# Keys and split queries of the attention's first unit made beside the last batch of the sums

## What was changed

The keys' and queries' buffers of the attention (`kk`, `q`) are now allocated outside both functions; `kk` also serves as the sums' own key buffer. In the last batch of the sums each tile from 6 to 11 runs one of the six key steps, with the mean as one plain float32 matmul in place of two fp32r ones on halves. The last batch's own keys and its two query heads move to earlier tiles. The queries of batch 0 are split there too. The attention's opening loses its key steps, and its rows of context are rounded between its first scores.

```diff
-        SQUARE_AT, MEAN_AT, ROOT_AT = 1, 2, 3
+        SQUARE_AT, MEAN_AT, ROOT_AT = 1, 2, {False: 3, True: 2}
+        FIRST_KEYS_AT, NK = 6, 2 * KC
+        def queries_at(i, last, t, after):
+            return [(n, 2 * i + n) for n in range(2) if t - after == ((0, 3) if last else (4, 8))[n]]
+        def keys_at(i, last, t):
+            c, n = divmod(t, TPC)
+            if last:
+                return {0: [(i, 1, 0)], 2: [(i, 1, 1)], 3: [(i, 2, 0)], 5: [(i, 2, 1)]}.get(t, [])
 ...
 # sums, TensorE
+            def key_project(n):
+                if n == 0:
+                    pe.wait_ge(proj_free, NH + 1)
+                    pe.wait_ge(ks_lo, 4 * B * KC)
+                wait(pe, k_full, n - 1)
+                c, y = n // 2, slice(n % 2 * HD, (n % 2 + 1) * HD)
+                for d in range(DC):
+                    last = mm3(nc, (proj, keys_ps)[n % 2][:, 0:CH], wk0[0][:, d, y], wk0[1][:, d, y],
+                               ct[0][:, c, d, :], ct[1][:, c, d, :], d == 0, d == DC - 1)
+                last.then_inc(kproj_done, 1)
+            def key_mean(n):
+                pe.wait_ge(ksq_done, n + 1)
+                wait(pe, kmean_free, n)
+                nc.tensor.matmul(mean[:, 0:CH], mean_mat[:].bitcast(F32), work[:, n % 2, :],
+                                 start=True, stop=True).then_inc(kmean_done, 1)
 # in step(), after values, features, add, keys:
+                    if last and t > FIRST_KEYS_AT:
+                        key_mean(t - FIRST_KEYS_AT - 1)
+                    if last and t >= FIRST_KEYS_AT:
+                        key_project(t - FIRST_KEYS_AT)
 ...
             add(B - 1, NG - 1)
+            key_mean(NK - 1)
             turn(B - 1)
 # ScalarE: key_root(t - 7), key_square(t - 6); VectorE, before read_blocks:
+            def key_normalise(n):
+                dve.wait_ge(krs_done, n + 1)
+                nc.vector.tensor_tensor(work[:, n % 2, :], (proj, keys_ps)[n % 2][:, 0:CH], work[:, n % 2, :],
+                                        ALU.mult).then_inc(k_full, 1)
+                dve.wait_ge(k_full, n + 1)
+                nc.vector.tensor_copy(kk[:, n // 2, n % 2, :], work[:, n % 2, :]).then_inc(k_hi, 1)
+                    if last and t in (7, 8):
+                        split_first_queries(t - 7)
             run_peeled(dve, step)
+            key_normalise(NK - 1)
             read_blocks(B - 1)
 ...
 # attention: the opening is gone from TensorE, ScalarE, VectorE and GpSimd
-            for part, i in SEQ:
-                key_step(0, 0, part, i)
             batch(0, True, False)
 # attention, VectorE, scores()
+        FIRST_ROWS = ((), range(0, 3), range(3, 6), range(6, KT))
                     nc.vector.tensor_reduce(nmx[:, j:j + 1], mn[:, j, :], AX, ALU.min).then_inc(nmx_done, 1)
+                    if u == 0 and not before:
+                        for t in FIRST_ROWS[j]:
+                            split_n(b, t)
```

More of the change, by code:

```diff
@@ L220, in sums_and_queries @@
         mean_mat = p.sb("mean_mat", [128, 128], F32R)
-        work = p.sb("work", [128, 2, NTOK])
+        work = p.sb("work", [128, 2, CH])
         sq = [p.sb(f"sq{i}", [128, 2, NTOK], F32R) for i in range(2)]
@@ L261, in one, with split_at @@
             return slice(n, n + 1) if isinstance(n, int) else bass.ds(n, 1)
[L263 to L272, removed]
+        def split_at(i, last, t):
+            c, n = divmod(t, TPC)
+            if n != 1 or (last and c > 0):
+                return []
+            return [(i, c + 2)] if c + 2 < KC else [(i + 1, c + 2 - KC)]
+        def queries_at(i, last, t, after):
+            return [(n, 2 * i + n) for n in range(2) if t - after == ((0, 3) if last else (4, 8))[n]]
+        def keys_at(i, last, t):
+            c, n = divmod(t, TPC)
+            if last:
+                return {0: [(i, 1, 0)], 2: [(i, 1, 1)], 3: [(i, 2, 0)], 5: [(i, 2, 1)]}.get(t, [])
+            if n not in (0, 2):
+                return []
+            return [(i, c + 1, n // 2)] if c + 1 < KC else [(i + 1, 0, n // 2)]
         def run_peeled(eng, step):
@@ L409, in mean_square @@
                 last.then_inc(mean_done, 1)
-            def step(i, first, last):
[L412 to L429, removed]
+            def key_project(n):
[8 more added lines that the diff above has]
+                last.then_inc(kproj_done, 1)
@@ new lines, in key_mean @@
+            def key_mean(n):
[3 more added lines that the diff above has]
+                                 start=True, stop=True).then_inc(kmean_done, 1)
+            def step(i, first, last):
+                for t in range(KT):
+                    values(i, t)
+                    features(i, t)
+                    if t % GROUP == GROUP - 1:
+                        if t >= GROUP:
+                            add(i, t // GROUP - 1)
+                        elif not first:
+                            add(i - 1, NG - 1)
+                    for which in keys_at(i, last, t):
+                        keys(*which)
+                    if t == 4 and not first:
+                        turn(i - 1)
+                    if last and t > FIRST_KEYS_AT:
+                        key_mean(t - FIRST_KEYS_AT - 1)
+                    if last and t >= FIRST_KEYS_AT:
+                        key_project(t - FIRST_KEYS_AT)
+                    for k, h in queries_at(i, last, t, MEAN_AT):
+                        mean_square(h, k)
+                    for k, h in queries_at(i, last, t, 0):
+                        project(h, k, i)
@@ L474, in square @@
                 wait(act, proj_done, h + 1)
[L475 removed]
+                nc.scalar.activation(work[:, k, 0:NTOK], proj[:, 0:NTOK], ACT.Square, bias=zero[:, 0:1]).then_inc(sq_done, 1)
             def root(h, k):
                 wait(act, mean_done, h + 1)
[L480 removed]
+                nc.scalar.activation(work[:, k, 0:NTOK], mean[:, 0:NTOK], ACT.Ln, bias=eps[:, 0:1]).then_inc(mean_free, 1)
@@ L481, in root @@
                 wait(act, mean_free, h + 2)
-                nc.scalar.activation(work[:, k, :], work[:, k, :], ACT.Exp, scale=-0.5, bias=zero[:, 0:1])\
+                nc.scalar.activation(work[:, k, 0:NTOK], work[:, k, 0:NTOK], ACT.Exp, scale=-0.5, bias=zero[:, 0:1])\
                     .then_inc(rs_done, 1)
-            def step(i, first, last):
[L486 to L509, removed]
@@ new lines, in split_a, with key_square, key_root @@
+            def split_a(w, n):
+                act.wait_ge(a_loaded, 16 * (n + 1))
+                nc.scalar.activation(w[0][:], raw_a[:], ACT.Copy).then_inc(a_hi, 1)
+            def key_square(n):
+                act.wait_ge(kproj_done, n + 1)
+                wait(act, k_lo, n - 1)
+                nc.scalar.activation(work[:, n % 2, :], (proj, keys_ps)[n % 2][:, 0:CH], ACT.Square,
+                                     bias=zero[:, 0:1]).then_inc(ksq_done, 1)
+            def key_root(n):
+                act.wait_ge(kmean_done, n + 1)
+                nc.scalar.activation(work[:, n % 2, :], mean[:, 0:CH], ACT.Ln, bias=eps[:, 0:1]).then_inc(kmean_free, 1)
+                act.wait_ge(kmean_free, n + 1)
+                nc.scalar.activation(work[:, n % 2, :], work[:, n % 2, :], ACT.Exp, scale=-0.5, bias=zero[:, 0:1])\
+                    .then_inc(krs_done, 1)
@@ new lines, in step @@
+            def step(i, first, last):
+                for t in range(KT):
+                    if t % GROUP == 0:
+                        wait(act, sums_done, NG * i + t // GROUP - 1)
+                    wait(act, feat_done, 2 * (i * KT + t) + 1)
+                    nc.scalar.activation(kp[:, t % RING, 0:512], feat[0:KP, 0, :], ACT.Relu,
+                                         bias=zero[0:KP, 0:1]).then_inc(kp_low, 1)
+                    if t == 3 and not first:
+                        take_sums(i - 1)
+                    for which in keys_at(i, last, t):
+                        keys(*which)
+                    if last and t > FIRST_KEYS_AT:
+                        key_root(t - FIRST_KEYS_AT - 1)
+                    if last and t >= FIRST_KEYS_AT:
+                        key_square(t - FIRST_KEYS_AT)
+                    for k, h in queries_at(i, last, t, SQUARE_AT):
+                        square(h, k)
+                    for k, h in queries_at(i, last, t, ROOT_AT[last]):
+                        root(h, k)
+                    for which in split_at(i, last, t):
+                        split(*which)
+                    if first and t == 1:
+                        split_heads(0)
+                    if not last and t == KT - 1:
+                        split_heads(i + 1)
+                    if first and t == 3:
+                        split_a(wk0, 0)
+                    if first and t == 6:
+                        act.wait_ge(a_lo, 1)
+                        nc.scalar.dma_start(raw_a[:], a["wv0"].rearrange("(c p) n -> p c n", p=128)).then_inc(a_loaded, 16)
+                    if first and t == 10:
+                        split_a(wv0, 1)
```

(103 more changed lines are left out.)

41 lines of the change are left out of this document (23 added, 18 removed).

## What the kernel has to compute

```python
# layer 0
q = rms_norm((layernorm(x) @ Wq).reshape(B, S, 16, 128), q_norm_w)
k = rms_norm((ctx @ Wk).reshape(B, 1500, 4, 128), k_norm_w)
scores = einsum('bqhd,bkhd->bhqk', q, repeat(k, 4)) * 128 ** -0.5
out = einsum('bhqk,bkhd->bqhd', softmax(scores), repeat(ctx @ Wv, 4)) @ Wo
# layer 1, linear attention: 16 heads of 16, 64 features
k_prime = relu(einsum('bhnd,fd->bhnf', heads(ctx @ Wk.T + bk), Wkf)) * mask
kv, k_sum = einsum('bhnf,bhne->bhfe', k_prime, v), k_prime.sum(axis=2)
```

## The kernel as it stood

| what | value |
|---|---|
| profiled execution | 1340.9 us, its span 1339.2 us |
| TensorE (PE) busy | 1208.7 us, 90% of the span |
| VectorE (DVE), ScalarE (ACT), GpSimd (POOL) busy | 888.2, 735.8, 538.3 us |
| the attention's roots' first pass (L914, ACT, 128x500, x96) | mean 678 ns |
| its splitting of the keys (L1103, POOL, 128x500, x96) | mean 1349 ns |

### Profiler output for the unedited kernel

The page is one execution under the profiler, slowest core; times in us unless marked ns, Lnnn a source line. Parts: engine busy times, 40 slices in busy tenths (PEclk is TensorE's granted clock), DMA queues, the critical chain, the costliest instruction groups (busy, mean ns, idle before and its releaser), DMA issues. The chain is left out here.

```text
span 1339.2 us, 27117 instructions
## 1 busy us (share of the span) xinstructions
PE 1208.7 (90%) x9559; PEld 1042.2 (78%) x9559; DVE 888.2 (66%) x1860; ACT 735.8 (55%) x1263; POOL 538.3 (40%) x560
## 2 busy tenths in 40 slices
PE   6999999999679999999999999999999587967797
PEld 4888888888548888788887888878888485845686
DVE  5655666656377877878778788787776675343533
ACT  4655655555347667566675666657665214422542
POOL 2332332323055363653536535364352333521452
PEclk9999999999879999999999999999999797978799
DMA  5111111110021111011110101100000420005000
GB/s 167 41 41 54 38 54 31 39 38 1 26 69 46 47 47 47 16 36 41 46 46 18 41 33 46 46 21 25 0 1 1 147 92 1 1 9 207 1 1 14
DMA packets 38747, 56.04 MB, mean 42 GB/s; under 512 B 3058, under 2 KB 37154, under 8 KB 38178
## 3 DMA queue, kind: packets, MB, share of 16 engines
q1 hardware_dynamic: 38146, 54.75, 12.9%
q10 hardware_dynamic: 544, 0.52, 0.1%
HBM read 54.81 MB, written 0.46 MB: 41 GB/s over the span
## 5 line engine op out<-in xcount | busy, mean ns | idle before, releaser
L1098 POOL TENSOR_TENSOR att_sq<-att_work,att_sq 128x500 fp32r<-128x500 f32 x96 | 127.2, 1325 | 185.5 <-DVE att_sq L996 185.5
L1103 POOL TENSOR_TENSOR att_k<-att_work,att_k 128x500 fp32r<-128x500 f32 x96 | 129.5, 1349 | 159.5 <-DVE att_k L1004 159.5
L101 PE MATMUL att_csum<-att_pT,att_cn 125*128 125x448 f32 x384 | 155.0, 404 | 1.4 <-DVE att_pT L1042 0.4
L920 ACT ACTIVATE att_pr<-att_pr,att_nmx 112x1500 f32<-112x1500 f32 (+1 forms) x96 | 108.6, 1131 | 67.6 <-DVE att_nmx L1033 67.6
L103 PE MATMUL att_csum<-att_pT,att_cn 125*128 125x448 f32 x384 | 140.0, 365 | 0.0
L102 PE MATMUL att_csum<-att_pT,att_cn 125*128 125x448 f32 x384 | 139.4, 363 | 0.0
L1042 DVE TENSOR_TENSOR att_pT<-att_ring,att_pT 125x448 fp32r<-125x448 f32 x192 | 118.2, 616 | 22.5 <-ACT att_pT L936 22.3
L545 DVE SCALAR_TENSOR_TENSOR kvs_ks<-kvs_keys_ps,kvs_bk,kvs_ks 64x500 fp32r<-64x500 f32 x96 | 70.9, 738 | 88.4 <-ACT kvs_ks L457 86.9
L350 PE MATMUL kvs_feat<-kvs_f,kvs_ks 128*125 128x256 f32 x768 | 114.0, 285 | 13.0 <-DVE kvs_kp L600 11.3
L1030 DVE TENSOR_SCALAR_CACHE_REDUCE att_pr<-att_ring 112x500 f32<-112x500 f32 x192 | 120.6, 674 | 4.0 <-PE att_ring L103 2.3
L851 PEld LDWEIGHTS att_ring<-all_ident,att_pr 112*125 112x125 f32 x768 | 110.2, 189 | 14.1 <-ACT att_pr L920 2.2
(11 more groups left out here) (258 smaller groups left out, 3259.9 us busy)
## 6 DMA issues: line engine op xcount, KB each, us to landing
attention_raw_t<-in_ctxT SPq DMA_DIRECT2D x45, 500.0 KB, 3.9
att_raw_n<-in_ctx SPq DMA_DIRECT2D x16, 750.0 KB
w_gate<-in_gate SPq DMA_DIRECT2D x1, 2112.0 KB, 9.4
w_up<-in_up SPq DMA_DIRECT2D x1, 2112.0 KB, 14.1
kvs_raw_q<-in_wq SPq DMA_DIRECT2D x8, 256.0 KB, 3.6
wo_raw<-in_wo SPq DMA_DIRECT2D x4, 512.0 KB, 6.6
w_down<-in_down SPq DMA_DIRECT2D x1, 2048.0 KB, 18.5
w_gate<-in_gate SPq DMA_DIRECT2D x1, 1760.0 KB, 13.7
```

The source lines that it names most:

```text
L101: nc.tensor.matmul(out, w_lo, x_hi, start=start, stop=False, skip_group_check=True)
L920: nc.scalar.activation(pr[:, j, keys], pr[:, j, keys], ACT.Exp, scale=-1.0, bias=nmx[:, j:j + 1], accum_out=z[:, 4 * u + j, c:c + 1]).then ...
L1098: nc.gpsimd.tensor_tensor(sq[1][:, i % 2, :], work[:, i % 2, :], sq[0][:, i % 2, :].bitcast(F32), ALU.subtract).then_inc(sq_lo, 1)
L1103: nc.gpsimd.tensor_tensor(k[1][x], work[:, i % 2, :], k[0][x].bitcast(F32), ALU.subtract).then_inc(k_lo, 1)
```

## Timing with the edit

Run time stayed within half a per cent, down by 0.47%.

The changed kernel takes 1334.15 us (median of 20 runs; the kernel before 1341.26 in as many). The ratio is 0.9953, with a 95% interval of 0.9942 to 0.9963: about 6.3 us faster, within 2%; the medians differ by 7.1 us. One run of the kernel before took 1535.13 us and is left out of the ratio. The forecast was 1328.6 us with a range from 1318 to 1338: the time lies in the range, and the gain by the ratio is just under half of the 13.2 us forecast.

What follows compares the result with a forecast made beforehand. TensorE was taken to bound the sums and latency the attention's opening; -31.7 + 12 + 2.5 + 4 = -13.2 us gave 1328.6 us, 1.0% less, range 1318 to 1338.

Steps and rivals of the forecast that it cites:

- 31.7 us go with the opening: Attention's opening, first projection to first scores: bound by latency, its six key steps move out, -31.7 us.
- The last batch gets 12 us longer, as TensorE is its limit: Tiles 6 to 11 of the sums' last batch: six key steps cost 12.6 us, less about 0.6 idle, +12 us.
- The last key step adds 2.5 us at the barrier: Before the blocks are read: the last step's root, product and rounding do not hide, +2.5 us.
- The steps hide on ScalarE and VectorE, one a tile: Last batch of the sums: squares, roots, products and query splits need less than a tile's 4 to 5 us.
- the rival by which each tile waits 3 us: Last batch: mean and next projection wait in six tiles, adding 18 us, giving 1347 us; no chance of its own.
- The scores and their maxima take 15 us in place of 11, as they meet a wait that the slow opening hid: +4 us: Attention's first scores: VectorE waits for the untransposed context's first half, possibly a fallen clock behind it, +4 us.
- After the opening nothing changes: Attention behind its opening: no change, as loads go in order and the transposed load lands before its first split.

Runs made afterwards that it cites:

- the rows loaded ahead: The changed kernel, with batch 0's untransposed context loaded beside the sums' last batch into a buffer shared by both phases; roundings stay; 1333.60 us, ratio 0.9944.
- all rows behind the scores: On top of the kernel with the late rows, context rows 0 to 5 are rounded behind the fourth group of scores, none between groups; 1327.44 us, ratio 0.9890.
- the kernel with the late rows: The changed kernel, with batch 0's context rows 6 to 11 rounded and split one a tile in the first unit, from tile 1; 1330.36 us, ratio 0.9928.

## Looking back

### Why the gain was half of the forecast

The main cause of what was measured: taking the six key steps out of the attention's opening brings the first scores 19.05 us forward, but from there to the fourth context product (the probabilities times a tile of context rows) the kernel now needs 33.3 us in place of 21.9. Of these 11.3 us, 10.2 come back when the context rows are out of the way. Each of these twelve "rows" is a tile of 125; it must be loaded, rounded on VectorE and subtracted on GpSimd. Before, the load and the roundings were hidden behind the slow opening, and the subtractions beside the scores (395.76 to 404.18 us). With the rows loaded one phase earlier and the last six handled one a tile in the attention's first unit the stretch takes 23.1 us, and the kernel 1325.6 us. The step of the forecast that failed is its last, that nothing changes behind the scores: it put the second half of the rows at nothing, and the stretch from the last maximum to the fourth product grew by 7.4 us.

- **"31.7 us go with the opening."** Right: the first scores now stand where the first projection stood, right behind the barrier.
- **"The last batch gets 12 us longer, as TensorE is its limit."** Right in kind, 10.2 us measured (44.8 to 55.0). A mean took 0.83 us where 0.75 had been estimated (mean and first projection matmul start 1.06 us ahead of the second, whose pace is 0.23), a projection 1.36. Only five of the six means stand ahead of the last sums, and the idle stretches of TensorE that the timeline lists in the batch fell from 6.1 to 4.4 us, where the forecast had counted on 0.6 less. Part of that idle time is stretches in which the engine waits for nothing that the profile shows, 3.1 us before and 2.0 after; their cause was not tried. Leaving out four of every six projection matmuls, 5.4 us of work, took 4.2 us from the batch and 5.7 from the kernel's median.
- **"The last key step adds 2.5 us at the barrier."** 2.1 measured: from the end of the last sums to the attention's first matmul 5.27 us before, 7.40 after.
- **"The steps hide on ScalarE and VectorE, one a tile."** Right; the rival by which each tile waits 3 us did not come about. TensorE's named waits in tiles 6 to 11 are one of 1.47 us, ahead of the first key step.
- **"The scores and their maxima take 15 us in place of 11, as they meet a wait that the slow opening hid: +4 us."** The size came out, 14.9 us for 11.0, or 3.9. The wait for the first half of the row load was there, 1.34 us on VectorE and 2.11 us on TensorE, and so was the slow pace behind it (matmuls of 500 columns 0.42 us apart from 384.7 to 388 us). With the load made a phase earlier and the last six rows late, the scores and maxima still took 12.7 us. So about half of the 3.9 is not the wait but the roundings between the groups and a longer slow start of TensorE (5.1 us, before 3.3), which the forecast did not name: that the size fits is partly luck.
- **"After the opening nothing changes."** This is the step that failed. Only the first half of the row load had been priced. The six rows of the second half are asked for behind the fourth group of scores and ahead of everything that the first context product needs. They cost VectorE 3.56 us of waiting for the load, 3.44 us of roundings in contest with GpSimd, and GpSimd took the first square only behind them. TensorE idled 4.59 us, and its clock was granted at 0.50 from 395 to 400 us. From the last maximum to the fourth product it took 18.4 us, before 11.0: 7.4 us that the sum had at nothing. The rows 6 to 11 are not needed before the seventh product. Handling them there, one a tile, gave back 8.5 us up to the fourth product.
- **Why the second half is late.** With everything that SyncE issues behind the rows held until they had landed, the second half came 2.9 us earlier (388.13 in place of 391.04 us) and the kernel took 1330.3 us. The rest goes with the 112 GB/s at which the row load runs even alone. The forecast had read only the first half's landing from the trace of before, and let the loads go in order. In the trace after, the transposed ones ran beside the second half of the rows: 189 to 309 GB/s from 383.5 to 390 us, against 112 alone.
- **The rest of the attention.** The lead shrinks by 0.05 us a unit, from 7.69 us in the first unit to 6.99 in the fifteenth. That, and what the stages behind add, stays open.

In sum: -31.7 +0.3 (the batch starts later) +10.2 +2.1 = -19.1 us at the first scores (19.05 before rounding), +3.9 at the scores and +7.4 behind them = -7.7 at the fourth product, and -6.3 us by the ratio at the end.

### What to carry to other kernels

When slow work is taken out of an opening, list everything else that ran in its shadow, loads above all, each piece with the time it lands counted from the start of the phase and the first instruction that asks for it; a trace of before shows a landing only if something waited for it. Place preparatory work by when its result is needed, on every engine that it passes through: six rows needed only at the seventh product stood ahead of the first, on VectorE and again on GpSimd. And a wait of TensorE can be paid twice. Behind the 4.59 us of idling of the changed kernel, the 2.48 us with the rows loaded ahead and the 1.86 us with all rows behind the scores, the matmuls of the context products ran 0.57 us long in place of 0.36 for some microseconds; behind the 1.72 us among the scores of the kernel with the late rows the clock stayed up (granted 1.00).

### What the runs showed of the hardware

- The pace of six roundings (fp32r from float32, 125x256) beside GpSimd's subtractions depends on who comes first. Where VectorE had them ready in a row they took 1.29 us together, and GpSimd's six subtractions 5.32. Where VectorE stood at a load first, they took 3.44 us and GpSimd's 4.51: the median rounding then took 0.81 us in place of 0.29. The Trainium skill, in SBUF — State Buffer, section "Who interferes with whom", says that a cast can run in a mode of two ports, one pair of which GpSimd shares, and that whoever issues first holds the shared pair for the whole instruction while the other waits. The numbers agree: in the first case it is a GpSimd subtraction that took 1.51 us, with a median of 0.74. Which of two waiting instructions gets the pair is not shown.
- A load of 125 partitions alone ran at 112 GB/s with 0.3 of the DMA engines busy. The loads issued once it had landed, of 128 partitions first, ran at 327 to 419 GB/s with 0.9.
- A plain float32 matmul of 500 columns took 0.83 us of TensorE and leaves two records; an fp32r one 0.23. Two fp32r matmuls on halves, as in the attention's means, took 0.46 us (402.01 to 402.47 in the kernel after), but need VectorE and GpSimd to make the halves.
